# Field-pair items with the batch on the output's partitions, summed by ScalarE

### What does this kernel compute?

```python
# B = 512 rows, 40 fields, embeddings of 64; param is 64 x 780 x 64, one matrix for each pair of fields
e = jnp.stack([tbl_k[ids[:, k]] for k in range(40)], axis=1)       # 512 x 40 x 64
p, q = e[:, rowidx], e[:, colidx]                                  # 780 pairs
z = jnp.einsum('bie,fie,bif->bi', p, param, q)                     # z[b, i] = p^T W_i q
h = jnp.concatenate([z, dense_ctx], axis=1)                        # 512 x 796
h = jnp.maximum(h @ W_top1 + b_top1, 0.0)                          # 796 -> 512
h = jnp.maximum(h @ W_top2 + b_top2, 0.0)                          # 512 -> 256
y = h @ W_top3
```

### What was edited?

Of the 100 items of a pass, 30 (kind "B") are computed with the batch on the output's partitions: TensorE loads 64x128 of e_pairs (128 batch rows of one field) as weights and streams 512 columns of parameter tiles, four couples wide. VectorE multiplies the two banks by the gathered rows of these four couples, which are kept untransposed for couples 0 to 7. ScalarE then passes over each 64-column stretch of the product with the accumulator output, 16 times an item, and each time writes one column of z_cols. Behind the last transposed couple, TensorE turns z_cols (240 such columns and the dense inputs) in two blocks through bank 7, and these take the place of two z blocks in the MLP. The other 70 items ("F") stay as they were. From couple 14 on, couples are transposed and copied two at a time; the gather ring has 8 places instead of 16, the ring of products 7 instead of 8; the first layer's weights come in four loads through two buffers.

```diff
+PASS_BT = BT // PASSES
+FOURS = {c: (0, 4) if c in (15, 17, 18) else (0,) for c in range(8, COUPLES)}
+ROW_COUPLES = 8
+
+
+def items_of_a_pass():
+    items = []
+    for c in range(1, COUPLES):
+        fours = FOURS.get(c, ())
+        ms = range(4 * len(fours), c - c % 2)
+        f = [("F", ((c, c, m, m), (c, c, m + 1, m + 1))) for m in ms[::2]]
+        if c % 4 == 3:
+            f.append(("F", ((c - 2, c - 2, c - 3, c - 3), (c, c, c - 1, c - 1))))
+            f.append(("F", ((c - 3, c - 2, c - 3, c - 2), (c - 1, c, c - 1, c))))
+        b = [("B", (c, m, i)) for m in fours for i in range(PASS_BT)]
+        total, every = len(f) + len(b), len(f) // len(b) if b and c < COUPLES - 1 else 1
+        for i in range(total):
+            if b and (not f or i % (every + 1) == every):
+                items.append(b.pop(0))
+            else:
+                items.append(f.pop(0))
+    return items
+
+
+PASS = items_of_a_pass()
+ITEMS = len(PASS)
 ALL_ITEMS = PASSES * ITEMS
-LAST_COUPLE = [max(max(s[:2]) for s in SLOTS[2 * i:2 * i + 2]) for i in range(ITEMS)]
-CHUNK = 4
-CHUNKS = ITEMS // CHUNK
-ZT = 64
-ZB = -(-NT // ZT)
+F_ITEMS = [i for i, x in enumerate(PASS) if x[0] == "F"]
+B_ITEMS = [i for i, x in enumerate(PASS) if x[0] == "B"]
+NF, NB = len(F_ITEMS), len(B_ITEMS)
+B_GROUPS = [(c, m) for c in FOURS for m in FOURS[c]]
+CHUNK = 8
+CHUNKS = (2 * NF + 4 * len(B_GROUPS)) // CHUNK
+
+
...
+ZF = -(-4 * NF // 64)
+Z_WINDOWS = 16
+DENSE_COL = 16 * len(B_GROUPS)
+ZC = -(-(DENSE_COL + DENSE) // P)
+ZB = ZF + ZC
...
+WEIGHT_RING, G_RING, PROD_RING, B_RING = 6, 8, 7, 3
+SESSION, BEHIND, SUM_BEHIND = 4, 2, 2
+LEAD = 7
+W1_AT = 150
+GROUPS = [(c,) for c in range(14)] + [(c, c + 1) for c in range(14, PASSES * COUPLES, 2)]
+STARVED, EARLY_GROUPS = 7, 12
+GROUP_OF = {c: g for g, cs in enumerate(GROUPS) for c in cs}
...
+    steps, groups, sums, late, turned = [], 0, [], [], 0
     for n in range(ALL_ITEMS):
-        if n == W1_AT:
-            steps += [("W", c) for c in range(W1_CHUNKS)]
-        lead = 1 if couples < EARLY_COUPLES else LEAD
-        while couples < PASSES * COUPLES and couple_at(min(n + lead, ALL_ITEMS - 1)) >= couples:
-            steps.append(("T", couples))
-            couples += 1
+        if n >= W1_AT and n % 10 == 0 and (n - W1_AT) // 10 < W1_CHUNKS:
+            steps.append(("W", (n - W1_AT) // 10))
+        while groups < len(GROUPS) and group_at(n + 1 if STARVED <= groups < EARLY_GROUPS else n) >= groups:
+            if groups < STARVED:
+                steps += [("S", x) for x in sums]
+                sums = []
+            steps.append(("T", groups))
+            groups += 1
         steps.append(("M", n))
-        while sums + SESSION <= ALL_ITEMS and n >= sums + SESSION - 1 + BEHIND:
-            steps += [("S", q) for q in range(sums, sums + SESSION)]
-            sums += SESSION
-    return steps + [("S", q) for q in range(sums, ALL_ITEMS)]
-
-
-def build(nc, tables, ids, chunks, w1, ident, sel, dense_sel, dense, b1, w2, b2, w3, out):
+        (sums if kind(n) == "F" else late).append(n)
+        while late and n >= late[0] + SUM_BEHIND:
+            steps.append(("R", late.pop(0)))
+        if len(sums) >= SESSION and n >= sums[SESSION - 1] + BEHIND:
+            steps += [("S", x) for x in sums[:SESSION]]
+            sums = sums[SESSION:]
+            if EARLY_GROUPS <= groups < len(GROUPS) and group_at(min(n + LEAD, ALL_ITEMS - 1)) >= groups:
+                steps.append(("T", groups))
+                groups += 1
+            elif groups == len(GROUPS) and turned < ZC - 1:
+                steps.append(("C", turned))
+                turned += 1
+    return steps + [("R", x) for x in late] + [("S", x) for x in sums] + [("C", x) for x in range(turned, ZC)]
...
+        kept = sb("kept", [P, BT, 2 * ROW_COUPLES * EMB])
+        gathered = sb("gathered", [P, G_RING, PASS_BT, 2 * EMB])
         e_pairs = sb("e_pairs", [P, COUPLES, BATCH])
-        weights = sb("weights", [P, WEIGHT_RING, 2 * CHUNK * P])
+        weights = sb("weights", [P, WEIGHT_RING, CHUNK * P])
         prod = sb("prod", [P, PROD_RING, 2, 2, HALF])
-        w1_raw = sb("w1_raw", [P, W1_CHUNKS, 2 * H1])
+        b_prod = sb("b_prod", [P, B_RING, 2, 8, EMB])
+        z_cols = sb("z_cols", [P, BT, ZC * P])
+        w1_raw = sb("w1_raw", [P, 2, 2 * H1])
...
+                rows, (arrived, _) = rows_of(n), rows_sem(n)
                 for k in (2 * c, 2 * c + 1):
-                    for i in range(BT // PASSES):
-                        bt = BT // PASSES * p + i
+                    for i in range(PASS_BT):
+                        bt = PASS_BT * p + i
                         pool.indirect_dma_start(
-                            out=gathered[:, n % G_RING, i, k % 2, :], out_offset=None, in_=tables[k],
+                            out=rows[i][:, EMB * (k % 2):EMB * (k % 2 + 1)], out_offset=None, in_=tables[k],
                             in_offset=bass.IndirectOffsetOnAxis(ap=ids_sb[:, bt, k:k + 1], axis=0))\
-                            .then_inc(couple_in[n % G_RING], 16)
+                            .then_inc(arrived, 16)
...
+                elif what == "R":
+                    (c, m, i), b = PASS[n % ITEMS][1], b_count(n) - 1
+                    bt, col = PASS_BT * (n // ITEMS) + i, 16 * B_GROUPS.index((c, m))
+                    act.wait_ge(prod_done, n + 1)
+                    for x in range(16):
+                        part = b_prod[:, b % B_RING, x // 8, x % 8, :]
+                        last = nc.scalar.activation(part, part, ACT.Copy, accum_out=z_cols[:, bt, col + x:col + x + 1])
+                    last.then_inc(summed, 1)
+                elif what == "C":
+                    act.wait_ge(turned, n + 1)
+                    nc.scalar.copy(z_hi[:, ZF + n, :], psum[:, E_BANK, :]).then_inc(zc_hi_done, 1)
...
+                elif what == "M":
+                    b, (c, m, i), p = b_count(n) - 1, PASS[n % ITEMS][1], n // ITEMS
+                    dve.wait_ge(u_done, n + 1)
+                    for x in range(m, m + 4):
+                        dve.wait_ge(kept_in[ROW_COUPLES * p + x], 16 * 2 * PASS_BT)
+                    if b >= B_RING:
+                        dve.wait_ge(summed, b - B_RING + 1)
+                    bt, u = PASS_BT * p + i, item_bank(n)
+                    e = kept[:, bt:bt + 1, P * m:P * (m + 4)].to_broadcast([P, 2, 4 * P])
+                    nc.vector.tensor_tensor(b_prod[:, b % B_RING].rearrange("q o j f -> q o (j f)"), psum[:, u:u + 2, :], e,
+                                            ALU.mult).then_inc(prod_done, 1)
...
+                elif what == "C":
+                    dve.wait_ge(zc_hi_done, n + 1)
+                    nc.vector.tensor_tensor(z_lo[:, ZF + n, :], psum[:, E_BANK, :], z_hi[:, ZF + n, :].bitcast(f32),
+                                            ALU.subtract).then_inc(zc_lo_done, 1)
...
+            def multiply_f(n):
+                ring, at = item_ready(n)
+                for j, slot in enumerate(PASS[n % ITEMS][1]):
                     for o in range(2):
                         rows = slice(EMB * o, EMB * (o + 1))
                         last = nc.tensor.matmul(psum[:, item_bank(n) + o, HALF * j:HALF * (j + 1)],
-                                                weights[rows, c % WEIGHT_RING, at:at + P],
-                                                e_pairs[rows, SLOTS[2 * i + j][o], batch_half(n // ITEMS)],
+                                                weights[rows, ring, at + P * j:at + P * (j + 1)],
+                                                e_pairs[rows, slot[o], batch_half(n // ITEMS)],
                                                 start=True, stop=True, skip_group_check=True)
                 last.then_inc(u_done, 1)

...
...
+            def multiply_b(n):
+                ring, at = item_ready(n)
+                c, _, i = PASS[n % ITEMS][1]
+                bt = PASS_BT * (n // ITEMS) + i
+                for o in range(2):
+                    rows = slice(EMB * o, EMB * (o + 1))
+                    last = nc.tensor.matmul(psum[:, item_bank(n) + o, :], e_pairs[rows, c, P * bt:P * (bt + 1)],
+                                            weights[rows, ring, at:at + 4 * P], start=True, stop=True)
+                last.then_inc(u_done, 1)
...
+            def turn_sums(n):
+                if n == 0:
+                    pe.wait_ge(e_done, len(GROUPS))
+                    pe.wait_ge(dense_in, 16)
+                else:
+                    pe.wait_ge(zc_lo_done, n)
+                c, m = B_GROUPS[min(8 * n + 7, len(B_GROUPS) - 1)]
+                pe.wait_ge(summed, b_count(ITEMS * (PASSES - 1) + PASS.index(("B", (c, m, PASS_BT - 1)))))
+                for bt in range(BT):
+                    last = nc.tensor.transpose(psum[:, E_BANK, P * bt:P * (bt + 1)], z_cols[:, bt, P * n:P * (n + 1)],
+                                               ident_sb[:])
+                last.then_inc(turned, 1)
...
```

(1 more changed line is left out.)

### Where does the old version spend its time?

How to read it: one execution, slowest core, us unless ns; L and a number is a source line. 1 busy time by engine, 2 the same in 40 slices (tenths; PEclk the granted TensorE clock), 3 DMA queues, 4 the chain that set the end, 5 groups by cost and what they waited for, 6 DMA issues and landing times.

```text
span 364.7 us, 7796 instructions
## 1 busy us (share of the span) xinstructions
PE 331.6 (91%) x3400; PEld 226.0 (62%) x3400; DVE 240.8 (66%) x217; ACT 27.3 (7%) x63; POOL 161.0 (44%) x168
## 2 busy tenths in 40 slices
PE   0145799999999999999899999999999999999996
PEld 0023476666667676666566667676666767676873
DVE  0006187878787887879578787887978788794010
ACT  1000001000000000000250000000000000000010
POOL 5777777777777777777777920000000000000000
PEclk9999699999999999999999999999999999999999
DMA  7415633434343433434334231322323130000000
GB/s 242 162 28 183 221 116 112 125 102 140 90 140 86 144 120 105 138 92 142 87 85 141 70 117 59 117 75 100 102 75 117 59 115 2 2 2 2 0 1 0
DMA packets 13712, 34.80 MB, mean 95 GB/s; under 512 B 4192, under 2 KB 4448, under 8 KB 13552
## 3 DMA queue, kind: packets, MB, share of 16 engines
q1 hardware_dynamic: 8560, 29.06, 22.9%
q0 software_dynamic: 5120, 5.25, 6.9%
HBM read 34.30 MB, written 0.00 MB: 94 GB/s over the span
## 4 chain that ended last, share of the span: by engine, by line
PE 88%; POOL 6%; issue 2%; DMA 2%; DVE 0%; ACT 0%
PE psum L280 50%; PE psum L295 25%; POOL gathered L189 6%; PE psum L264 4%; DMA gathered<-in_tbl,ids_sb 2%; PE psum L329 2%; PE psum L321 2%; PE psum L323 2%; PE psum L322 2%; PE psum L336 1%; DMA ids_sb<-in_idx 1%; DVE prod L238 0%; PE psum L302 0%; ACT e_pairs L203 0%; ACT e_pairs L220 0%
## 5 line engine op out<-in xcount | busy, mean ns | idle before, releaser
L238 DVE TENSOR_TENSOR prod<-psum,e_pairs 128x1024 f32<-128x1024 f32 x200 | 232.6, 1218 | 87.0 <-PE psum L280 86.9
L280 PE MATMUL psum<-e_pairs,weights 64*128 64x256 f32 x1600 | 197.5, 391 | 0.0
L280 PEld LDWEIGHTS psum<-e_pairs,weights 64*128 64x128 f32 x1600 | 149.7, 189 | 40.1 <-issue 24.7
L189 POOL DMA_INDIRECT gathered<-in_tbl,ids_sb x160 | 151.5, 947 | 50.9 <-issue 48.2
L295 PE MATMUL psum<-prod,sel_sb 128*32 128x256 f32 x1600 | 97.7, 384 | 0.2 <-DVE prod L238 0.2
L295 PEld LDWEIGHTS psum<-prod,sel_sb 128*32 128x32 f32 x1600 | 47.0, 110 | 43.7 <-DVE prod L238 10.2
L264 PE MATMUL psum<-ident_sb,gathered 128*128 128x128 f32 x80 | 18.6, 317 | 29.8 <-DMA gathered<-in_tbl,ids_sb 28.8
L264 PEld LDWEIGHTS psum<-ident_sb,gathered 128*128 128x128 f32 x80 | 8.5, 148 | 42.9 <-issue 39.8
L203 ACT COPY e_pairs<-psum 128x256 f32<-128x256 f32 x40 | 14.9, 372 | 211.4 <-PE psum L264 211.4
L249 DVE TENSOR_SCALAR e_pairs<-psum,b_sb 128x512 f32<-128x512 f32 x2 | 1.5, 751 | 17.7 <-PE psum L323 17.7
L210 ACT CAST z_hi<-psum 128x256 fp32r<-128x256 f32 x14 | 5.2, 373 | 96.7 <-PE psum L295 90.2
(11 more groups left out here) (13 smaller groups left out, 13.2 us busy)
## 6 DMA issues: line engine op xcount, KB each, us to landing
weights<-in_chunks SPq DMA_DIRECT2D x50, 512.0 KB, 3.4
gathered<-in_tbl,ids_sb POOLq DMA_INDIRECT x160, 2.4
w_raw<-in_w SPq DMA_DIRECT2D x1, 2048.0 KB, 9.0
w_sb<-in_w SPq DMA_DIRECT2D x1, 512.0 KB
ids_sb<-in_idx SPq DMA_DIRECT2D x1, 80.0 KB, 1.8
ident_sb<-in_ident SPq DMA_DIRECT2D x1, 64.0 KB, 2.2
dense_sb<-in_dense SPq DMA_DIRECT2D x1, 32.0 KB
sel_sb<-in_sel SPq DMA_DIRECT2D x1, 31.0 KB, 3.5
```

What stands on the lines that cost most here:

```text
L189: pool.indirect_dma_start(out=gathered[:, n % G_RING, i, k % 2, :], out_offset=None, in_=tables[k], in_offset=bass.IndirectOffsetOnAxis(ap ...
L238: nc.vector.tensor_tensor(prod[:, n % PROD_RING].rearrange("q o j b -> q j o b"), u, e, ALU.mult)\
L280: last = nc.tensor.matmul(psum[:, item_bank(n) + o, HALF * j:HALF * (j + 1)], weights[rows, c % WEIGHT_RING, at:at + P], e_pairs[rows, SLO ...
```

### What were the times without the change?

| what | value |
| --- | --- |
| time, median of 3 runs | 366.49 us (366.14 to 367.26) |
| profiled execution | 366.5 us |
| its span | 364.7 us, granted clock 0.989 |
| PE busy | 331.6 us (91%) |
| DVE busy | 240.8 us (66%) |
| ACT busy | 27.3 us (7%) |
| POOL busy | 161.0 us (44%) |
| chain that ended last | PE 88%, POOL 6%, issue 2%, DMA 2% |

### What was predicted before the run?

The prediction took TensorE to bound the kernel where the change acts. From 366.5 us it took 27.9 for sums, added 1.9 for transposes, 3 for the VectorE fit and 8 for ScalarE: 351.5, given as 351 us, range 338 to 373.

### What happened to the run time?

Change in run time: +10.9%.

The changed kernel takes 406.87 us (404.31 to 407.4, four runs) against 366.5 us before. The ratio is 1.1085 with a 95% interval of 1.1033 to 1.1136. The profiled execution took 407.32 us, its span is 405.5 us.

What follows compares the result with a forecast made beforehand.

Steps and rivals of the forecast that it cites:

- Taking the selector sums from 60 of 200 items: On TensorE: 60 x 0.465 = 27.9 us saved, less 1.9 us for eight added transposes, 26 us net.
- the tighter fit with VectorE: TensorE's mean item 1.24 us against VectorE's 1.16, with only three bank pairs between them: 3 us of the saving lost.
- the start stays as it was: At the kernel's start, gathers keep TensorE waiting 28.8 us; this was to stay unchanged.
- VectorE's product costs the same in both layouts: On VectorE, a turned item's multiplication was to keep its 1.2 us.
- the term for ScalarE: In couples 8, 9, 15, 17 and 18, 960 accumulating passes on ScalarE were to add 8 us in all.
- the price of the accumulating pass: On ScalarE, a 64-column pass with its accumulator read was to start every 0.18 us, 2.9 us an item.
- ScalarE's hold-up of the others: ScalarE holds VectorE back about 7 us a pass, less what three buffers hide: 8 us in all.
- the way to be slower: Pass and read not overlapping, 0.25 us or more: ScalarE the limit from couple 8, about 25 us more a pass, 385 us.
- the three buffers of products: Buffers between VectorE and ScalarE, said to hide part of the roughly 7 us a pass that ScalarE holds VectorE back.
- Slower: The whole kernel ending slower by over 0.3%: chance 0.21.

### Why was the prediction wrong?

**The main cause.** The kernel got slower because ScalarE became the limit wherever turned items stand (the 30 items of kind "B" in each pass, couples 8 to 19). A 64-column accumulating pass starts every 0.24 us, 16 of them take 3.84 us an item, and 60 items 230 us. In the two stretches with turned items, 267 us long, ScalarE was busy for 241 us. With one pass an item in place of 16, the other sums left out and the rest as in the change, the kernel took 348.4 us instead of 406.9: ScalarE's passes cost 58.5 us. They turn a saving of 18.1 us into a loss of 40.4.

**What was right, and in part luck.** Taking the selector sums from 60 of 200 items was forecast to save 26 us on TensorE, less 3 us for the tighter fit with VectorE, so 343.5 us before ScalarE's price. With the passes nearly gone the kernel took 348.4 us. The number is 5 us off, but two errors hide in it. The prediction said that the start stays as it was; it got 3.9 us shorter (the first 16 items are summed at 58.2 us in place of 62.1). So the rest brought 14 us and not 23. The rows point to the 3 us for the fit with VectorE as the term that was too small: in the dense places its products stand end to end and let an item through only every 1.13 us, where TensorE needs 0.92 us for a turned item. That was not run alone. With 24 turned items in place of 60, all sums computed, the kernel took 349.5 us; the other 36, even with one pass each, brought 1.1 us more. VectorE's product costs the same in both layouts (1216 ns), as assumed.

**The step that failed** is the term for ScalarE: the price of the accumulating pass, and with it ScalarE's hold-up of the others. The prediction took 0.18 us a pass, from a guess of 0.1 to 0.3 between a 4-column copy of 162 ns and 1024-column casts 0.93 us apart, and priced the hold-up at 8 us. It measured 0.24 us and 58.5 us. No row showed a short pass or an accumulator read. The two runs that take it apart: sixteen plain passes of 64 columns start every 0.15 us and give 355.4 us; four passes of 256 columns, the same 1,024 columns with four reads, start every 0.40 us and give 349.4 us. So a pass with its read is about 0.19 us of fixed cost and 0.05 us of columns, and it is mostly the number of passes that is paid, not the data. The Trainium skill's page "ScalarE: Activation LUTs", section "What ACT_TABLE_LOAD costs", gives 186 ns + 0.833 ns a column for a pass with immediate operands and an overlap of 93 ns between neighbours; an estimate from that page for 64 columns is a pitch of 0.146 us. This case's runs agree: 0.15 us plain, and 0.83 ns a column between the passes of 64 and 256. It gives no price for the accumulator read, which is the 0.09 us more.

**The risk was seen, and its size was still too small.** The prediction named this as the way to be slower: 0.25 us or more a pass, as pass and read don't overlap, 4 us an item, ScalarE the limit from couple 8 on, about 25 us more in each half of the batch, 385 us. That ScalarE becomes the limit was right. The pitch was nearly right but for another reason: pass (247 ns) and read (193 ns) do overlap, and still make 0.24 us. The time was 22 us above; 8.5 of these are the prediction's own sum, as twice 25 us on its 343.5 make 393.5 and not 385. The prediction let ScalarE hold up VectorE through the three buffers of products; in the trace VectorE waits for these buffers for 1.8 us in all. What it left out is that ScalarE works its queue in order, and that this queue holds small copies that others wait for. At 150 us into the kernel two transposed couples waited 7 us for a 0.57 us copy behind the sums of turned items; TensorE stood for 7.5 us, VectorE for 8.1. With these copies and the z casts (16.3 us of work) moved to VectorE, and all 16 passes left, the kernel took 375.0 us. That is 32 us less: 16 us of shed work at the most, and the rest from waits that it no longer caused. So of the 58.5 us, about 27 remain as ScalarE's load (375.0 - 348.4) and about 32 come from having it share a queue with the copies. The split is rough, as the moved copies also load VectorE.

**A third, smaller layer is in the traces and was not isolated.** After such a wait TensorE's granted clock was 0.50 (1.2 GHz) for 6.3 us, and four items' sums took 3.64 us in place of 1.93. Over the whole execution the granted clock was 0.935, with one pass 1.0, and TensorE's busy time 327.2 against 309.3 us for the same instructions. How much of these 18 us lay on the path was not measured.

**Why the chances were off.** Slower had 0.21. The prediction compared a load (2.9 us) with the spacing of the densest items (2.3 to 2.6 us) and treated the excess as something to be added up item by item. But the time has a knee: 0.24, 1.6, 1.9, 2.4 and 3.84 us of ScalarE an item gave 348.4, 349.4, 352.7, 355.4 and 406.9 us. Where it lies could be estimated from the prediction's own figures. A stretch holds 54 items at 1.38 us and 30 turned ones at 0.92, 102 us of TensorE (101 us measured in the first, with one pass). ScalarE has 480 passes in it and about 3 us of copies, so it is the limit from 0.2 us a pass on. That is the middle of the guessed 0.1 to 0.3, and the chosen 0.18 stood just below it: slower deserved near even chances. At 0.24 us the same sum makes ScalarE's load 118 us, 16 more a stretch, so 343.5 + 32 = 375.5 us, near the 375.0 us that the kernel took with the copies out of its queue. The number of items acts the same way as the price: 12 turned items a pass instead of 30, each at the full price, gave 349.5 us with everything computed, faster than before by 4.6%.

### What carries over to other kernels?

Before work is moved to an idle engine, price it by its instruction count: here 960 short reductions were 230 us on an engine that was 7% busy, nearly four fifths of it fixed cost. Compare that with the room in the stretch where it lands, not with the whole span: 62% busy over the span was 90% in the 267 of 405 us where the work stood, and the rest of those 267 us was mostly waits that it had caused itself. And look at what else is in that engine's queue: a half-microsecond copy which the bounding engine waits for must not stand behind several microseconds of work that nobody is in a hurry for. The dose matters more than the idea: with 12 of these items a pass the kernel gained 4.6%, with 30 it lost 11%.

### What did the runs show of the hardware?

- An accumulating pass on ScalarE is two instructions. For 64 columns they show 240 to 247 ns and 187 to 193 ns, overlap, and start again every 0.24 us; without the read every 0.15 us; with 256 columns every 0.40 us.
- VectorE's 128x1024 product of PSUM with SBUF took 1216 ns whether its second operand was e_pairs or the kept rows; back to back they started every 1.13 us.
- TensorE idle but for 0.65 of 8.1 us came back with a granted clock of 0.50 and kept it for 6.3 us; in the two microseconds after that it was 0.97. Multiplications of one item took 2.08 us at 0.50, where those of two items took 2.00 us in a row at 246.6 us of the same kernel.
